# Turning x by VectorE's 32x32 block transpose and DMAs inside SBUF in place of TensorE

### Which function is being tuned?

```python
xn = _layernorm(x)
pre = einsum('btd,dp->btp', xn, W_toP);  U = einsum('btd,dpa->btpa', xn, W_U)
t = (U * W_V).sum(-1) + pre
Fg = sigmoid(einsum('btd,dp->btp', xn, W_F))
lam = sigmoid(Fg @ W_lam);  u_in = t @ B_mat
s = scan(s = lam * s + u_in)              # along the 1024 rows of a sequence
attn = (t + s @ C_mat) @ W_fromP
h = bitlinear(xn, w_fc) + gate * (xn @ v.T @ fast_b.T @ u.T)
ffn = bitlinear(relu(h)**2, w_proj)       # bitlinear: ternary weights times a scale
return x + attn + ffn
```

### Which lines change?

For every tile but the first, VectorE's block transpose turns each 32x32 block of the normed tile in its place, and 16 DMAs of SyncE, each from one group of 32 partitions to one group of 32 partitions, put the blocks where they belong. Each of them moves 32 partitions x 8 pieces of 32 elements (128 bytes), 32 KB; a tile is 512 KB. ScalarE and VectorE then read the turned tile from SBUF, not from PSUM. So that the turned tile is there in time, VectorE does the moments of tile i+2 at step 0 (before: step 2) and the norm and the turn at step 4 right behind the guess (before: norm at step 7). SyncE issues the 16 DMAs of tile i+2 ahead of the store of tile i-1 and the load of tile i+3. TensorE's turn is left for tile 0 alone; its waits move to the uz product.

```diff
@@ -39,6 +39,7 @@
 CH = TOK // P
 UNROLL = 4
 LAG = 2
+MOVE = 16 * 16
 QR = 4
 EPS = 1e-5
 NEWTON = 3
@@ -145,7 +146,9 @@
             sb(f"c_{n}", [P, CH]) for n in ("half", "quarter", "minus_half", "three_half", "count", "eps"))
         rstd = sb("rstd", [P, CH])
         newton = sb("newton", [P, CH])
-        xn = sb("xn", [P, CH, D])
+        xn = sb("xn", [P, KD, CH, P])
+        xblk = sb("xblk", [P, 2, KD, CH, P])
+        xT = sb("xT", [P, 2, KD, TOK])
         xT_h = sb("xT_h", [P, 2, KD, TOK], F32R)
         xT_l = sb("xT_l", [P, 2, KD, TOK], F32R)
         fg = sb("fg", [P, TOK])
@@ -207,6 +210,8 @@
         pool_steps = sem("pool_steps")
         rstd_done = sem("rstd_done")
         xn_done = sem("xn_done")
+        blk_done = sem("blk_done")
+        xT_moved = [sem(f"xT_moved{n}") for n in range(2)]
         xT_ready = sem("xT_ready")
         xTh_done = sem("xTh_done")
         xTl_done = sem("xTl_done")
@@ -272,6 +277,10 @@
             for k in range(UNROLL):
                 tile_steps(NT - UNROLL + k, k)
 
+        def moves(i, k):
+
+            return at(i, MOVE // 2, MOVE // 2 if k % 2 else 0)
+
         def is_tile(i, n):
             return isinstance(i, int) and i == n
 
@@ -293,7 +302,20 @@
             for n in range(1, UNROLL):
                 sp.dma_start(xbuf[:, n, :, :], x_t[n]).then_inc(x_loaded[n], 16)
 
+            def move_blocks(i, k):
+                slot = k % 2
+                sp.wait_ge(blk_done, at(i, 1, 0))
+                for a in range(4):
+                    turned = xblk[32 * a:32 * a + 32, slot, :, :, :].rearrange("p k c (b s) -> p (k c) b s", b=4)
+                    for b in range(4):
+                        placed = xT[32 * b:32 * b + 32, slot, :, :].rearrange("p k (c a s) -> p (k c) a s", c=CH, a=4)
+                        sp.dma_start(placed[:, :, a, :], turned[:, :, b, :]).then_inc(xT_moved[slot], 16)
+
+            move_blocks(1, 1)
+
             def tile_steps(i, k):
+                if not (isinstance(i, int) and i + 2 >= NT):
+                    move_blocks(i + 2, k + 2)
                 if is_tile(i, 0):
                     return
 
@@ -413,9 +435,13 @@
 
             def xT_high(i, k):
                 for half in range(KD):
-                    act.wait_ge(xT_ready, at(i, KD, half + 1))
+                    if is_tile(i, 0):
+                        act.wait_ge(xT_ready, half + 1)
+                        act.activation(xT_h[:, 0, half, :], m_bank[half][:, :], ACT.Copy).then_inc(xTh_done, 1)
+                        continue
+                    act.wait_ge(xT_moved[k % 2], moves(i, k))
                     act.wait_ge(p_ready, at(i, H, -H))
-                    act.activation(xT_h[:, k % 2, half, :], m_bank[half][:, :], ACT.Copy).then_inc(xTh_done, 1)
+                    act.activation(xT_h[:, k % 2, half, :], xT[:, k % 2, half, :], ACT.Copy).then_inc(xTh_done, 1)
 
             def gates(i):
                 act.wait_ge(f_ready, at(i, 1, 1))
@@ -566,17 +592,29 @@
                 dve.tensor_scalar(rstd[:, :].bitcast(I32), var_eps[:, :].bitcast(I32), -0.5, RSQRT_BITS,
                                   ALU.mult, ALU.add).then_inc(guess_done, 1)
 
+            def turn_blocks(i, k):
+                dve.wait_ge(xn_done, at(i, CH, CH))
+                if not (isinstance(i, int) and i < 3):
+                    dve.wait_ge(xT_moved[k % 2], at(i, MOVE // 2, (MOVE // 2 if k % 2 else 0) - MOVE))
+                dve.transpose(xblk[:, k % 2, :, :, :].rearrange("p k c d -> p (k c d)"),
+                              xn[:, :, :, :].rearrange("p k c d -> p (k c d)")).then_inc(blk_done, 1)
+
             def norm(i, k, chunks):
                 dve.wait_ge(rstd_done, at(i, 1, 1))
-                dve.wait_ge(xT_ready, at(i, KD, 0))
+                if is_tile(i, 1):
+                    dve.wait_ge(xT_ready, KD)
+                elif not is_tile(i, 0):
+                    dve.wait_ge(blk_done, at(i, 1, -1))
                 for c in chunks:
-                    dve.tensor_scalar(xn[:, c, :], xbuf[:, k % UNROLL, c, :], mean[:, c:c + 1],
+                    dve.tensor_scalar(xn[:, :, c, :],
+                                      xbuf[:, k % UNROLL, c, :].rearrange("p (k d) -> p k d", k=KD), mean[:, c:c + 1],
                                       rstd[:, c:c + 1], ALU.subtract, ALU.mult).then_inc(xn_done, 1)
 
             def xT_low(i, k):
                 for half in range(KD):
                     dve.wait_ge(xTh_done, at(i, KD, half + 1))
-                    dve.tensor_tensor(xT_l[:, k % 2, half, :], m_bank[half][:, :], xT_h[:, k % 2, half, :],
+                    whole = m_bank[half][:, :] if is_tile(i, 0) else xT[:, k % 2, half, :]
+                    dve.tensor_tensor(xT_l[:, k % 2, half, :], whole, xT_h[:, k % 2, half, :],
                                       ALU.subtract).then_inc(xTl_done, 1)
 
             def z_low(i, k):
@@ -718,10 +756,15 @@
                     if h == 0 and is_tile(i, 0):
                         split_q(0, 0)
                         norm(1, 1, range(CH))
+                        turn_blocks(1, 1)
                         t_low(0)
+                        if two_more:
+                            moments(2, 2)
                         continue
                     if h == 0:
                         t_low(i)
+                        if two_more:
+                            moments(i + 2, k + 2)
                     if h == 1 and is_tile(i, 0):
                         dve.wait_ge(wfrom_h_done, 1)
                         dve.tensor_tensor(wfrom_l[:, :], prep_bank(WF_STEP)[:, 0:D], wfrom_h[:, :],
@@ -730,10 +773,10 @@
                         xT_low(i + 1, k + 1)
                     if h == 2 and not is_tile(i, 0):
                         y_scaled(i - 1)
-                    if h == 2 and two_more:
-                        moments(i + 2, k + 2)
                     if h == 4 and two_more:
                         guess(i + 2)
+                        norm(i + 2, k + 2, range(CH))
+                        turn_blocks(i + 2, k + 2)
                     if h == 4 and not last:
                         z_low(i + 1, k + 1)
                     if h == 5 and not last:
@@ -742,8 +785,6 @@
                         add_residual(i - 1, k - 1)
                     if h == 6 and not last:
                         scan(i + 1, k + 1)
-                    if h == 7 and two_more:
-                        norm(i + 2, k + 2, range(CH))
                     split_q(i, h)
 
             run_tiles(dve, tile_steps)
@@ -762,16 +803,11 @@
                         n += 1
                 return ins
 
-            def turn_x(i):
-                pe.wait_ge(xn_done, at(i, CH, CH))
+            def turn_first_x():
+                pe.wait_ge(xn_done, CH)
                 for half in range(KD):
-                    if half == 0:
-                        pe.wait_ge(scan_done, at(i, 1, 0))
-                        pe.wait_ge(zl_done, at(i, 1, 0))
-                    else:
-                        pe.wait_ge(added, at(i, 2, -5))
                     for c in range(CH):
-                        ins = pe.transpose(m_bank[half][:, c * P:(c + 1) * P], xn[:, c, half * P:(half + 1) * P],
+                        ins = pe.transpose(m_bank[half][:, c * P:(c + 1) * P], xn[:, half, c, :],
                                            ident[:, :])
                     ins.then_inc(xT_ready, 1)
 
@@ -786,6 +822,8 @@
 
             def uz_product(i, k):
                 pe.wait_ge(xTl_done, at(i, KD, KD))
+                pe.wait_ge(scan_done, at(i, 1, 0))
+                pe.wait_ge(zl_done, at(i, 1, 0))
                 split3(m_bank[0][:, :], xparts(uz_h, uz_l, k), True, True).then_inc(uz_ready, 1)
 
             def decay_product(i):
@@ -876,7 +914,7 @@
                 for m in range(4):
                     ins = pe.transpose(b[0:R, m * P:(m + 1) * P], u_nat[:, 4 * n + m, :], ident[:, :])
                 ins.then_inc(prep_pe, 1)
-            turn_x(0)
+            turn_first_x()
             b = claim(WTB_STEP)
             pe.wait_ge(w_loaded["b"], 16)
             wait_read(pe, WT_STEP)
@@ -934,8 +972,6 @@
                     if first and h == 0:
                         second_layer_weights()
                     if not last:
-                        if h == 0:
-                            turn_x(i + 1)
                         if h == 2:
                             gate_product(i + 1, k + 1)
                         if h == 3:
```

### Where does the old version spend its time?

One profiled execution on the slowest core, in us unless ns is written; L12 is line 12 of the kernel. 1 busy time (PEld: TensorE's weight loads), 2 busy tenths in 40 slices (PEclk: granted clock), 3 DMA queues, 4 the chain that ended last, 5 costly groups with the idle time before them and its releaser, 6 DMA issues.

```text
span 835.3 us, 13538 instructions
## 1 busy us (share of the span) xinstructions
PE 809.6 (97%) x3794; PEld 665.7 (80%) x3794; DVE 647.6 (78%) x1196; ACT 506.7 (61%) x843; POOL 222.8 (27%) x753
## 2 busy tenths in 40 slices
PE   2889999999999999999999999999999999999997
PEld 2778888888888888888888888888888888888875
DVE  4768887778887777888777888777788877788764
ACT  3666665566666566666556666656666655666663
POOL 4342213333222333221333322233322133332100
PEclk9999999999999999999999999999999999999999
DMA  8000111110111110111111011111011111101001
GB/s 265 5 0 1 52 51 50 52 34 18 51 51 50 50 50 7 43 50 50 50 50 34 17 50 50 50 50 50 10 40 50 50 50 50 36 15 51 26 25 51
DMA packets 37946, 37.36 MB, mean 45 GB/s; under 512 B 2704, under 2 KB 37280, under 8 KB 37920
## 3 DMA queue, kind: packets, MB, share of 16 engines
q1 hardware_dynamic: 36000, 36.51, 13.5%
q10 hardware_dynamic: 1920, 0.54, 0.3%
HBM read 20.27 MB, written 16.78 MB: 44 GB/s over the span
## 4 chain that ended last, share of the span: by engine, by line
PE 94%; issue 2%; POOL 2%; DVE 1%; ACT 1%; DMA 0%; DVEq 0%; ACTq 0%; POOLq 0%
PE bank L828 27%; PE bank L821 27%; PE bank L761 21%; PE bank L822 7%; PE bank L774 4%; PE bank L842 3%; PE bank L803 1%; PE bank L804 1%; PE bank L794 1%; PE bank L793 1%; PE bank L892 0%; DVE xn L573 0%; POOL newton L361 0%; POOL newton L360 0%; PE bank L857 0%
## 5 line engine op out<-in xcount | busy, mean ns | idle before, releaser
L445 ACT ACTIVATE r_buf<-bank,s 128x512 f32<-128x512 f32 x256 | 176.5, 689 | 284.6 <-PE bank L822 283.0
L616 DVE CAST q_h<-q_buf 128x512 fp32r<-128x512 f32 x256 | 110.3, 431 | 152.0 <-ACT q_buf L451 150.3
L618 DVE TENSOR_TENSOR q_l<-q_buf,q_h 128x512 fp32r<-128x512 f32 x256 | 205.5, 803 | 8.8
L828 PE MATMUL bank<-q_h,tern 128*128 128x512 f32 x512 | 205.2, 401 | 0.8 <-DVE q_l L618 0.8
L821 PE MATMUL bank<-xT_h,tern 128*128 128x512 f32 x512 | 199.6, 390 | 0.3 <-ACT low_st L500 0.3
L828 PE MATMUL bank<-q_l,tern 128*128 128x512 f32 x512 | 199.8, 390 | 0.0
L821 PE MATMUL bank<-xT_l,tern 128*128 128x512 f32 x512 | 199.4, 389 | 0.0
L374 POOL TENSOR_TENSOR fg_l<-fg,fg_h 128x512 fp32r<-128x512 f32 x32 | 48.6, 1520 | 489.5 <-ACT fg_h L425 489.5
L451 ACT ACTIVATE q_buf<-r_buf 128x512 f32<-128x512 f32 x256 | 161.6, 631 | 10.9
L821 PEld LDWEIGHTS bank<-xT_h,tern 128*128 128x128 f32 x512 | 96.1, 188 | 21.3 <-ACT low_st L500 0.8
L821 PEld LDWEIGHTS bank<-xT_l,tern 128*128 128x128 f32 x512 | 96.1, 188 | 20.3
(11 more groups left out here) (138 smaller groups left out, 1144.1 us busy)
## 6 DMA issues: line engine op xcount, KB each, us to landing
xbuf<-L_attn_x SPq DMA_DIRECT2D x32, 512.0 KB, 4.3
out<-obuf SPq DMA_DIRECT2D x31, 512.0 KB, 3.0
wfc_nat<-L_ffn_w_fc SPq DMA_DIRECT2D x1, 1024.0 KB, 12.4
wpj_nat<-L_ffn_w_proj SPq DMA_DIRECT2D x1, 1024.0 KB, 9.5
wu_nat<-L_attn_W_U SPq DMA_DIRECT2D x1, 512.0 KB, 9.1
out<-obuf SPq DMA_DIRECT2D x2, 256.0 KB, 2.1
wv_all<-L_attn_W_V ACTq DMA_DIRECT2D x1, 256.0 KB, 5.6
wtop_nat<-L_attn_W_toP ACTq DMA_DIRECT2D x1, 128.0 KB, 6.9
```

What stands on the lines that cost most here:

```text
L445: act.activation(r_buf[:, h % 2, :], p_bank[h % 2][:, :], ACT.Relu, scale=s1[:, h:h + 1]).then_inc(r_done, 1)
L616: dve.tensor_copy(q_h[:, h % QR, :], q_buf[:, h % QR, :]).then_inc(qh_done, 1)
L618: dve.tensor_tensor(q_l[:, h % QR, :], q_buf[:, h % QR, :], q_h[:, h % QR, :], ALU.subtract).then_inc(ql_done, 1)
L828: ins = pe.matmul(y_bank[g][:, :], tern2[:, h, g * P:(g + 1) * P], m[:, h % QR, :], start=False, stop=(h == H - 1 and m is q_l))
```

### How long did it take before?

| | |
|---|---|
| median of 3 runs | 838.53 us (838.42 to 838.93) |
| span of the profiled execution | 835.3 us |
| TensorE busy | 809.6 us (97%) |
| VectorE busy | 647.6 us (78%) |
| ScalarE busy | 506.7 us (61%) |
| GpSimd busy | 222.8 us (27%) |
| chain that ended last | TensorE 94% |
| DMA queue of SyncE | 36,000 packets, 36.51 MB, 13.5% of 16 engines |

### Faster or slower?

The kernel now needs 37.5% more time.

| | before | after |
|---|---|---|
| median | 838.47 us (837.12 to 838.93, 4 runs) | 1150.46 us (1147.85 to 1153.17, 4 runs) |
| ratio | | 1.375 (95% interval 1.3717 to 1.3783) |
| span of the profiled execution | 835.3 us | 1151.4 us |
| TensorE busy, not busy | 809.6, 25.7 us | 913.6, 237.8 us |

What follows compares the result with a forecast made beforehand. TensorE bounds the kernel before; afterwards a loop of 14.7 + 15 = 29.7 us is 5 us over the old one, and 30 loops add 150 us, less a little for overlap: 975 us, range 870 to 1100.

Steps and rivals of the forecast that it cites:

- TensorE is the bound: Kernel before: TensorE's chain of waits has almost no gap, 24.68 us a tile; removing turns from 31 tiles gives at most 27 us.
- VectorE stands still for rstd: VectorE, norm right behind the guess: it stands still in order about 3.9 us while GpSimd's Newton steps finish rstd.
- the block transpose takes 1.3 us: VectorE, turn of x: 1.3 us assumed, since it reads and writes as many elements as the four norms of 1.38 us.
- Sixteen issues of 0.58 us: SyncE after the turn: 16 DMA issues precede store and load; load goes out about 10.4 us later, lands after 14.7 us.
- the issues of 128-byte pieces might cost twice as much: SyncE's issues of 256 short pieces: at twice the cost, the time would be far worse; no figure given.
- The rest of the loop is 15 us: VectorE, from the moments on: 25.4 us of work and stall less 10.5 us behind the turn; loop 29.7 us.
- If the load comes in time: Load of x on SyncE: if in time for VectorE's moments, the loop is about 25.5 us and the time near 865.
- The strongest way to the other side: VectorE's former 4.5 us idle a tile swallows the stall, load in time: TensorE stays bound, 812 us; faster had 0.04.
- a good rival: SyncE's order, from a follow-up experiment: only x behind the moves makes the time; store and load first gives 1,000 or less.

### Why was the prediction wrong?

The main cause: the change makes TensorE, which had a full tile of work queued and hardly waited, part of two chains of waits, each longer than the 23.8 us of work that a tile leaves it. The longer one, 34.7 us a tile in the mean, runs through the turn, sixteen DMA issues, the load of x behind them, the moments, the low part of the turned x, TensorE's gate product and back to VectorE's next guess for rstd. The other, 30.7 us in a tile of the run in which it stood alone, runs through the wait for rstd, the norm, the turn, the residual and TensorE's t product. With one plain copy in place of the sixteen moves (which leaves out putting the blocks in their places) and the norm and turn moved behind the residual, 879.66 us remained of 1150.46, against 838 before. That is shown by runs; the division between the two chains is not a sum, because each edit alone leaves a chain standing: the single copy alone gave 1021.11 us, the later norm and turn alone 1224.57, where the turn ends 8.1 us after the guess and not 6.3 and the longer chain grows with it.

Point by point, as the prediction put it:

- *TensorE is the bound, and eight turns of 0.87 us a tile can give back 27 us.* Right, but small. In the trace TensorE's busy time rose by 104 us all the same: 27 us less for the turns, so 131 us more for the rest. Behind its waits TensorE ran on at the lower clock: in one tile looked at, two stretches of 14 products had a granted clock of 0.51, with products 0.43 us apart and not 0.23. The prediction had no term for this. Its time without work rose by 212 us. 131 + 212 - 27 = 316 us, the difference of the two spans.
- *VectorE stands still for rstd for about 3.9 us, the block transpose takes 1.3 us.* Right: 3.4 and 1.245 us in the trace.
- *Sixteen issues of 0.58 us, the load goes out 10.4 us after the turn and lands 4.3 us later, 14.7 us together.* Nearly right: the moves have a median of 0.61 us, the load goes out 11.3 us after the turn and lands in 4.2 us, 15.5 us together. That the issues of 128-byte pieces might cost twice as much did not come true: sixteen took 10.43 us, 0.65 us each. A move of 32 KB landed 1.9 us after its issue, and the 16 DMA engines were 18.5% busy with all of SyncE's queue. The Trainium skill, page "DMA: Bandwidth & Descriptors", section "Anatomy of one DMA — SWDGE (gpsimd) path", puts a fixed cost of about 2 us on each DMA, mostly completion, and calls descriptor generation small; that is stated for GpSimd's path. This trace has about the same time from issue to landing on SyncE's path, 1.9 us for a move, without showing its parts, while sixteen issues in a row on SyncE are what costs here, 10.4 us.
- *The rest of the loop is 15 us, VectorE's 25.4 us of work less the 10.5 behind the turn.* This step failed. From the moments to the end of the turn the trace shows 20.4 us. VectorE's own work and its stall for rstd were added up as if nothing else stood on the way, but it also waits 6.57 us for q of step 3, the squared hidden output that stands ahead of the guess in its order: the low part of the turned x stands behind the late moments, TensorE's gate product waits 3.57 us for it, then runs 14 products at the lower clock, and only then comes hidden step 3. In the mean of the run a loop is 34.7 us, 10.0 us over the old tile of 24.68 us and not 5; 30 x 10.0 = 301 us is nearly the whole loss of 312.
- *If the load comes in time, the loop is about 25.5 us and the time near 865.* This failed in the same way, by adding up VectorE's time alone, and is the larger mistake. With the moments put back at step 2, so that x is no longer waited for, the kernel took 1027.49 us. The stall was priced as VectorE's time only; with the norm and the turn behind it, it also delays the residual, which starts 8.8 us behind the guess and not 4.1, and TensorE's t product must wait for the residual, because it writes the same PSUM bank. In the kernel before, with only the norm put right behind the guess, that alone made it 943.54 us. Of the 106.3 us by which the spans differ (941.6 against 835.3), TensorE's busy time shows 28.6 (838.2 against 809.6) and its time without work 77.7.
- *The strongest way to the other side: VectorE's 4.5 us of idle time a tile swallows the stall, 812 us.* It did not, as that 943.54 us shows: idle time that lies elsewhere in the tile does not help what comes behind the stall in order.

That x came late only because the load stands behind the moves was a good rival, and fell: with the store and the load issued first the kernel took 1144.59 us, since then the moves start 5.0 us after the turn, behind a store that waits for the residual, and arrive 3.86 us after ScalarE is ready for them. Both go through one queue of SyncE, and both results are needed for the next tile.

Why the kernel stays slower at 879.66 us, with neither the sixteen issues nor the wait for rstd, is seen in the trace of that run: norm and turn stand on VectorE ahead of the scan, and TensorE waits 51 us in all for the scan's result. By the spans (877.9 against 835.3, 42.6 us) the sum comes out: TensorE's time without work is 54.1 us longer (79.8 against 25.7), nearly all of it this wait, and its busy time 11.5 us shorter (798.1 against 809.6), as 27 us of turns are gone and the rest took 15.5 more. No run took this wait out. Nor was a kernel tried that turns x rightly without the two rings, for instance with the sixteen issues spread over two queues. The Trainium skill, page "VectorE: DVE Perf Modes", section "Rules for kernel authors", says to turn 128x128 on TensorE if PSUM can take the result; this case agrees for a tile of float32: 0.87 us of TensorE against 1.245 us of VectorE plus 10.4 us of issues.

### What carries over to other kernels?

When work is moved to an earlier step, follow what it now waits for, and then everything that stands behind it in order on that engine, up to the busiest engine: a stall of 3.4 us on VectorE became a wait of 4 us on TensorE and a stretch at the lower clock behind it. A tile's time is the longest ring of waits that comes back to the same instruction a tile later, with the other engines' work on it; the sum of one engine's work is only a lower bound. And two repairs that each leave another ring standing must be tried together: the single copy alone gave 129 us here, the later norm and turn alone lost 74, both together gave 271.

### What did the runs show of the hardware that was not expected?

- In one tile of the kernel after, TensorE's granted clock fell to 0.51 behind waits of 3.57 and 3.82 us, between stretches in which it was busy; 14 products of 512 columns then took 6.1 us, against 3.2 us at 0.23 us each. How much is lost differs from tile to tile: with only the norm moved in the kernel before, a wait of 2.62 us was followed by 4.80 us at 0.67 in one tile, and a wait of 2.60 us by 4.80 us at 1.00 in the next. Over the whole run of the kernel after, TensorE's busy time without the turns rose by 131 us.
- Sixteen DMAs inside SBUF of 32 KB in 128-byte pieces took 10.43 us to issue on SyncE (median 0.611 us each), while one straight copy of the same 512 KB, which does not put the blocks in their places, took 0.47 us to issue and landed 2.9 us later.
- VectorE's block transpose of 128x1024 float32 took 1.245 us each time, less than the norm of the same elements in four instructions (1.38 us).
